# Two of the four head copies of a key group made by ScalarE instead of VectorE, in the first attention layer

## The chip, the cores and the metric

The program runs on all eight cores of one Trainium2 chip. Each core has TensorE (PE: matrix multiplies, with PEld for its weight loads), VectorE (DVE), ScalarE (ACT), GpSimd (POOL), SyncE (SP) and DMA queues. The metric is the device time in microseconds of the slowest core for one launch; lower is better. The time of a launch is a little more than the profiled span of the slowest core, which runs from its first to its last instruction.

## The reference, cut to what matters

Two transformer layers on x of 32 x 128 x 128 (batches, tokens, features). Each layer has a cross-attention on a second tensor `ctx` and then a feed-forward block. The first layer's attention is the part that matters here:

```
qh = (layernorm(x) @ Wq.T + bq)  -> 16 heads of 8 features
kh = (ctx @ Wk.T + bk)           -> 16 heads of 8 features
vh = (ctx @ Wv.T + bv)           -> 16 heads of 8 features
scores = qh . kh / sqrt(8);  attn = softmax(scores);  out = attn @ vh
x = x + out @ Wo.T + bo
```

The first feed-forward block quantises activations by a maximum over all batches, so every core computes the first layer's attention for all 32 batches; the second layer is then computed by each core for four batches of its own.

## The kernel before, in words

**Groups and steps.** The 32 batches are handled in 8 groups (`c`, in the code "chunks") of CB = 4 batches. The function `layer(L)` writes one instruction stream for each engine, and each stream is an unrolled loop over steps `s` (from -12 to 37 in the first layer). Step `s` computes the scores of batch `s`, and around them later stages of earlier batches: the transposed scores and exponentials of batch `s - 3` (`scores_T`, `probs`), the product with the values of batch `s - 4` (`product_v`, `turn_out`), the normalised output of `s - 5` (`normalise`, `turn_normed`, `keep_out_F`) and its projection and residual for `s - 6` (`project_out`, `residual`). The order within a step is fixed by hand in each stream; an engine runs its stream strictly in order, and semaphores tie the streams together.

**Pieces.** Once in four steps each group goes through four "pieces": K (step 4c-5), V (4c-4), the transposed normalised x, XT (4c-3), and Q (4c-2). For each, TensorE computes it into bank 5 of PSUM (`piece`, lines 532 to 545), and ScalarE copies it out in the same step (`keep_piece`: HL for K and Q at line 742, VR for V at line 750, XNT at line 731). For K and Q, VectorE makes the low half one step later (`make_low`, line 863), and TensorE's next piece waits for that.

**Spreading the keys over the heads.** `scores` contracts over 32 rows, which hold four heads, with the keys of one head at a time nonzero. KD has four copies of a group's keys (128 x 512, f16), each multiplied by one column of `head_mask`. `spread_k` on VectorE (lines 866 to 875) makes all four copies in step 4c-2, after the second maxima of that step; groups 0 and 8 are made at other steps in the same way. Group 1 alone is spread by ScalarE (`spread_second_k`, lines 754 to 760, in step 1). The copies are read from step 4c on (`scores`, line 569). GpSimd waits in step 4c-2 (`spread_done`) until the copies are made before it normalises x for the next group.

**ScalarE's order within a step** is: `probs(t, 0)`, `probs(t, 1)`, `keep_maxima`, `keep_out_T`, `probs(t, 2)`, `store_maxima`, `keep_piece`, `keep_out_F`, `probs(t, 3)`, with t = s - 3. **TensorE's order** is: `scores(s, 0)`, `scores_T(t, 0)`, `project_out`, `scores_T(t, 1)`, `turn_maxima`, `product_v`, `scores(s, 1)`, `scores_T(t, 2)`, the piece, `scores_T(t, 3)`, `turn_normed`, `turn_out`. The transposed scores have two banks, so `scores_T(t, g)` waits for the exponential two before it (line 583); so `scores_T(t, 1)` of a step waits for `probs(t, 3)` of the step before. **VectorE's order** is: `normalise`, `maxima(s, 0)`, `make_low`, `residual`, statistics, `maxima(s, 1)`, statistics, `spread_k`, `chunk_max`. `turn_maxima` on TensorE waits for `normalise` of the same step (the output OQ, line 884), because they share a bank. All scores from batch 3 on use one pair of banks, so `scores(s, h)` waits for the maxima before it (line 894).

Of the kernel before, what the change touches and what calls it, by code (L numbers as in the profile page):

```python
# [25 lines left out]
ACT = mybir.ActivationFunctionType  # L26
# [8 lines left out]
HG = 4  # L35
NG = H // HG
CB = 4
# [41 lines left out]
def build(nc, x, ctxT, w, consts, outT):  # L79
    ds = bass.ds  # L80
    with ExitStack() as top:
        def sb(name, shape, dt=F32):
            return top.enter_context(nc.sbuf_tensor(name, shape, dt))

        def sem(name):
            return top.enter_context(nc.semaphore(name))
# [28 lines left out]
        HL = sb("HL", [P, 2, 4, CT], F16)  # L115
        KD = sb("KD", [P, 2, HG, CT], F16)
# [60 lines left out]
        q_hi, q_lo, k_hi, k_lo = range(4)  # L177
# [23 lines left out]
        K_PIECE, V_PIECE, XT_PIECE, Q_PIECE = range(4)  # L201
# [6 lines left out]
        def layer(L):  # L208
# [5 lines left out]
            first = L == 0  # L214
            nb = B if first else OB
            chunks = nb // CB
# [8 lines left out]
            else:  # L225
                PIECES = []
            order = {(c, p): n for n, (_, c, p) in enumerate(PIECES)}
            at_step = {}
            for step, c, p in PIECES:

                at_step.setdefault(step, []).append((c, p))
            LOWS = [(c, p) for _, c, p in PIECES if p in (K_PIECE, Q_PIECE)]
            low_order = {cp: n for n, cp in enumerate(LOWS)}
            START = -12 if first else 0
# [10 lines left out]
            def load_x(eng, n):  # L245
                eng.dma_start(X[:, CB * n:CB * (n + 1), :],
                              x[CB * n:CB * (n + 1)].rearrange("b s d -> s b d")).then_inc(x_in[n], 16)
# [14 lines left out]
            def q_slot(c):  # L262
                return c % 2
# [4 lines left out]
            with ExitStack() as own:  # L268
# [11 lines left out]
                if first:  # L280
# [9 lines left out]
                    act_spread = sem("k_spread_by_act")  # L290
# [3 lines left out]
                piece_mm, kept, low = (sem(f"{n}_{t}") for n in ("piece_mm", "piece_kept", "low_made"))  # L294
                stored_q = [sem(f"q_stored{u}_{t}") for u in range(2)]
                prob_in = [sem(f"probs_operands_loaded{u}_{t}") for u in range(2)]
                s_mm, maxed = sem(f"scores_ready_{t}"), sem(f"maxima_taken_{t}")
# [7 lines left out]
                otz = sem(f"out_bank_zeroed_{t}")  # L305
                root = sem(f"own_root_{t}") if first else None
                NPROB = (1 if first else 0) + HG

                def wait(eng, semaphore, value):
                    if value > 0:  # L310
                        eng.wait_ge(semaphore, value)

                def alive(b):
                    return 0 <= b < nb

                def spread_done(eng, c):

                    if c == 1:
                        eng.wait_ge(act_spread, 1)
                    else:  # L320
                        eng.wait_ge(spread, c + 1 - (c > 1))

                def late(s):

                    return not first and s == nb

                with nc.Block() as block:
                    @block.sync
                    def _(sp):
# [74 lines left out]
                        if first:  # L404

                            load_k(chunks)
                            u = q_slot(chunks)
                            sp.wait_ge(prob_in[u], 16 * (NPROB * (chunks // 2) + 1))

# [109 lines left out]
                    def _(pe):  # L519
# [53 lines left out]
                        def scores_T(b, g):  # L573
# [10 lines left out]
                            if g == 0:  # L584
                                if b % CB == 0:
                                    pe.wait_ge(prob_in[u], 16 * NPROB * (c // 2 + 1))
                                pe.wait_ge(m_in[b % 2], 16 * (b // 2 + 1))
# [136 lines left out]
                    def _(act):  # L724
# [26 lines left out]
                                                     src.rearrange("p (m d) -> p m d", d=DK))  # L751
                            ins.then_inc(kept, 1)

                        def spread_second_k():

                            act.wait_ge(kept, order[1, K_PIECE] + 1)
                            for h in range(HG):
                                ins = nc.scalar.activation(KD[:, 1, h, :], HL[:, 1, k_hi, :], ACT.Copy,
                                                           scale=head_mask[:, h:h + 1])
                            ins.then_inc(act_spread, 1)  # L760

                        def probs(b, g):
                            act.wait_ge(st_mm, b * NG + g + 1)

                            wait(act, pv, 2 * (b - 2) + g // 2 + 1)
                            nc.scalar.activation(PT[:, b % 2, g, :], bank[2 + g % 2], ACT.Exp, scale=SCALE).then_inc(exped, 1)  # L766

                        def keep_maxima(b):
                            act.wait_ge(m_turned, b + 1)

                            wait(act, m_in[b % 2], 16 * (b // 2))
                            nc.scalar.mul(MT[:, b % 2, :], bank[6][0:H, 0:S], -1.0 / MSCALE).then_inc(m_kept, 1)

                        def store_maxima(b):
                            u, tok = q_slot(b // CB), slice(b % CB * S, (b % CB + 1) * S)
                            act.wait_ge(m_kept, b + 1)
                            if first and b in (0, CB):
                                act.wait_ge(zeroed[u], 1)
                            act.dma_start(QD[u][MROW:MROW + 1, :, :, tok].rearrange("p g h t -> p (g h) t"),
                                          MT[:, b % 2, :]).then_inc(m_in[b % 2], 16)  # L780

                        def keep_out_T(b):
                            act.wait_ge(pv, 2 * b + 2)
                            wait(act, turned, b - 1)
                            nc.scalar.copy(OT[:, b % 2, :], bank[4][:, 0:2 * S]).then_inc(ot_kept, 1)  # L785

                        def keep_out_F(b):
                            act.wait_ge(of_turned, b + 1)
                            wait(act, proj, b - 1)
                            nc.scalar.copy(OF[:, b % 2, :], bank[7][:, 0:S]).then_inc(of_kept, 1)  # L790
# [23 lines left out]
                        for s in range(START, LAST):  # L814
                            t_, o = s - TL, s - TL - 1
                            if first and s in X_BY_ACT:
                                load_x(act, 2 + X_BY_ACT.index(s))
                            if alive(t_):
                                probs(t_, 0)
                                probs(t_, 1)  # L820
                            if alive(s - 1) and not late(s):
                                keep_maxima(s - 1)
                            if alive(o):
                                keep_out_T(o)
                            if alive(t_):
                                probs(t_, 2)
                            if late(s):
                                keep_maxima(s - 1)
                            if alive(s - 1):
                                store_maxima(s - 1)  # L830
                            for c, p in at_step.get(s, []):
                                keep_piece(c, p)
                            if first and s == 1:
                                spread_second_k()
                            if first and s == -5:
                                act.wait_ge(biases_mm, 1)
                                nc.scalar.copy(BO[:, :, :], bank[7][:, 0:2 * D]).then_inc(biases_made, 1)
                                act.wait_ge(clips_in, 16 * len(clip_loads))
                                nc.scalar.activation(SIG[:, :], clips[:, :], ACT.Exp, scale=-1.0).then_inc(expd, 1)
                            if alive(o - 1):  # L840
                                keep_out_F(o - 1)
                            if alive(t_):
                                probs(t_, 3)
# [4 lines left out]
                    def _(dve):  # L848
# [17 lines left out]
                        def spread_k(c):  # L866

                            u = q_slot(c)
                            dve.wait_ge(kept, order[c, K_PIECE] + 1)
                            if c >= 2:  # L870
                                dve.wait_ge(s_mm, 2 * (c - 1) * CB)
                            for h in range(HG):
                                ins = nc.vector.tensor_scalar(KD[:, u, h, :], HL[:, u, k_hi, :], head_mask[:, h:h + 1],  # L873
                                                              None, ALU.mult)
                            ins.then_inc(spread, 1)
# [156 lines left out]
        def packed_parts(first_column, matrices, layer):  # L1032

            return [part[:, first_column:first_column + 2 * D * matrices].rearrange("p (n l d) -> p n l d", n=matrices, l=2)
                    [:, :, layer, :] for part in (packed, consts["packed"])]
# [424 lines left out]
        def moe():  # L1460
# [18 lines left out]
            with ExitStack() as own:  # L1479
# [44 lines left out]
                with nc.Block() as block:  # L1524
# [157 lines left out]
                    def _(dve):  # L1682
# [86 lines left out]
                        for j in BY_DVE:  # L1769
# [3 lines left out]
                                 for u in range(2)] for n in "kq")  # L1773

        layer(0)
        ffn()
        layer(1)
# [49 lines left out]
```

## Time and profile before

| | |
|---|---|
| median of 3 runs | 297.53 us (297.01 to 329.96) |
| the profiled execution's own time | 297.81 us |
| span of its slowest core (core 1) | 296.0 us |
| spans of the eight cores | 292.5 to 296.0 us |
| busy on the slowest core | PE 266.1 us (90%), DVE 234.8 (79%), ACT 192.3 (65%), POOL 155.1 (52%) |
| starts of the first layer's first and last maximum (line 894) on core 1 | 17.20 and 154.45 us |

The profiled execution took 1.8 us more than the span of its slowest core. Start times in the rows below are counted from the start of the core's span. A mean busy share over the whole span mixes the first layer's attention with two feed-forward blocks; for the change only the stretch of the first attention counts.

### The profile page before, as it was taken

To read this page: it belongs to the slowest core of one execution; us is meant where nothing else is said; L and a number is where in the kernel's file an instruction comes from. 1 tells how busy PE (TensorE), PEld (TensorE's weight loads), DVE (VectorE), ACT (ScalarE), POOL (GpSimd) and SP (SyncE) were. 2 spreads that over 40 slices of the span, in tenths; PEclk is the share of its full clock that TensorE was granted. 3 is DMA by queue.
4 is the path that set the end of the run, shared out by engine and by line. 5 is a ranking of instruction groups with operands and counts; after the bars stand their busy time and mean duration, and the time that the engine had idled before them with its cause. 6 is when DMAs were issued, how large, how long until landed. Compare 5 with 4: busy or idle time off the path is not lost. (4 is left out here: it accounts for less than half of the span.)

```text
span 296.0 us, 7024 instructions; the slowest of 8 cores (292.5 to 296.0 us)
## 1 busy us (share of the span) xinstructions
PE 266.1 (90%) x2440; PEld 165.2 (56%) x2440; DVE 234.8 (79%) x573; ACT 192.3 (65%) x404; POOL 155.1 (52%) x213
## 2 busy tenths in 40 slices
PE   8899997999999999999998877674779898999995
PEld 8764554766666576665655574221763367644442
DVE  4679885999999999999998974999659425788663
ACT  6327784787788788787877549996213572556653
POOL 8168629018979697897692413555037001206771
PEclk9999997999999999999999999999599999999999
DMA  6865575825475745556320000000003000000000
GB/s 132 220 134 164 150 160 159 193 61 155 102 218 127 189 143 144 158 156 179 110 57 3 1 2 0 1 0 0 2 1 107 4 0 2 3 0 0 0 3 35
DMA packets 26005, 24.27 MB, mean 82 GB/s; under 512 B 4145, under 2 KB 23794, under 8 KB 25970
## 3 DMA queue, kind: packets, MB, share of 16 engines
q1 hardware_dynamic: 21072, 18.91, 24.1%
q0 software_dynamic: 1008, 3.34, 4.8%
q10 hardware_dynamic: 3890, 1.57, 2.3%
q8 instruction: 20, 0.33, 0.5%
q14 instruction: 15, 0.12, 0.2%
HBM read 16.33 MB, written 7.34 MB: 80 GB/s over the span
## 5 line engine op out<-in xcount | busy, mean ns | idle before, releaser
L894 DVE TENSOR_REDUCE M<-PS 128x8 bf16<-128x1024 f32 x72 | 87.2, 1216 | 7.5 <-PE PS L569 6.7
L766 ACT ACTIVATE PT<-PS 128x512 f32<-128x512 f32 x144 | 82.6, 600 | 13.9 <-PE PS L588 12.3
L588 PE MATMUL PS<-QDW,KPB 97*128 97x512 f16 x144 | 54.7, 388 | 2.2 <-DMA QDW<-MT 2.0
L615 PE MATMUL PS<-PT,VR 128*25 128x128 f32 x1152 | 39.8, 278 | 0.0
L1070 PE MATMUL PS<-onesf 128*128 128x128 f32 x224 | 34.5, 304 | 3.9 <-PEq L1232 2.1
L1070 PEld LDWEIGHTS PS<-onesf 128*128 128x128 f32 x224 | 30.8, 214 | 6.4 <-issue 4.3
L615 PEld LDWEIGHTS PS<-PT,VR 128*25 128x25 f32 x1152 | 30.1, 105 | 2.4 <-issue 1.7
L569 PE MATMUL PS<-KD,HL 32*128 32x512 f16 x144 | 28.1, 388 | 1.4 <-DVE M L894 1.4
L1522 POOL TENSOR_TENSOR HLE<-HE,HH 128x512 f16<-128x512 f32 x15 | 17.3, 1158 | 19.2 <-ACT HH L1638 19.0
L426 POOL TENSOR_TENSOR NWT<-MV,CONST 128x4 f32<-128x4 f32 x14 | 2.8, 197 | 44.0 <-DVE KD L873 24.5
L588 PEld LDWEIGHTS PS<-QDW,KPB 97*128 97x128 f16 x144 | 13.4, 97 | 21.8 <-issue 19.3
L154 POOL TENSOR_TENSOR RSTD<-VAR,CONST 128x3 f32<-128x3 f32 (+2 forms) x5 | 3.9, 774 | 39.2 <-DVE VAR L149 38.3
L785 ACT COPY OT<-PS 128x256 f32<-128x256 f32 x36 | 13.4, 372 | 16.4 <-PE PS L615 16.4
L882 DVE RECIPROCAL REC<-PS 128x16 f32<-128x16 f32 x36 | 9.1, 253 | 15.6 <-PE PS L627 15.2
L627 PEld LDWEIGHTS PS<-packed,OT 128*128 128x128 f32 x144 | 19.1, 191 | 3.7 <-ACT OT L785 1.3
L627 PE MATMUL PS<-packed,OT 128*128 128x72 f32 x144 | 20.7, 265 | 0.4 <-ACT OT L785 0.2
L742 ACT ACTIVATE HL<-PS,packed 128x512 f16<-128x512 f32 x17 | 11.7, 687 | 12.0 <-PE PS L536 8.4
L1437 ACT ACTIVATE SL<-PS,SWX 128x512 f32<-128x512 f32 (+1 forms) x24 | 16.7, 762 | 0.0
L1383 PE MATMUL PS<-XQ,WGT 128*128 128x512 bf16 (+1 forms) x24 | 9.5, 397 | 7.2 <-ACT XQ L1428 3.6
L569 PEld LDWEIGHTS PS<-KD,HL 32*128 32x128 f16 x144 | 6.8, 91 | 15.7 <-issue 6.8
L642 PE MATMUL PS<-packed,OF 128*128 128x128 f32 x72 | 14.7, 286 | 0.4 <-ACT OF L790 0.4
L1696 DVE TENSOR_TENSOR HU<-PS,SLE 128x512 f32<-128x512 f32 x17 | 11.5, 689 | 4.4 <-PE PS L1528 4.2
(227 smaller groups left out, 597.5 us busy)
## 6 DMA issues: line engine op xcount, KB each, us to landing
k_scratch<-HL SPq DMA_DIRECT2D x27, 128.0 KB, 2.9
q_scratch<-HL SPq DMA_DIRECT2D x27, 128.0 KB, 3.9
KPB<-k_scratch SPq DMA_DIRECT2D x9, 384.0 KB
QDW<-q_scratch SPq DMA_DIRECT2D x36, 96.0 KB
CX<-in_ctxT SPq DMA_DIRECT2D x9, 256.0 KB, 4.8
X<-in_x SPq DMA_DIRECT2D x6, 256.0 KB, 5.5
w_raw<-in_w POOLq DMA_DIRECT2D x6, 256.0 KB, 5.0
w_raw<-in_w POOLq DMA_DIRECT2D x3, 320.0 KB, 3.6
```

The costliest lines, as they stand in the source:

```text
L569: ins = nc.tensor.matmul(bank[at + k], HL[rows, u, q_hi, tok], KD[rows, u, :, tok], start=first, stop=True, tile_position=(rows.start, 0))
L588: nc.tensor.matmul(bank[2 + g % 2], KP[u][0:MROW + 1, g, tok], QD[u][0:MROW + 1, g, :, tok], start=first, stop=True).then_inc(st_mm, 1)
L615: ins = nc.tensor.matmul(bank[4][32 * c:32 * c + VS, half * S:(half + 1) * S], values[:, start:start + VS], PT[:, b % 2, n // HG, n % HG * ...
L627: ins = nc.tensor.matmul(bank[6][:, half * NP * VW:(half + 1) * NP * VW], OT[:, b % 2, half * S:(half + 1) * S], used_rows, start=True, st ...
L642: nc.tensor.matmul(bank[7][:, S:S + D], OF[:, b % 2, :], WO[:, L, :], start=True, stop=True).then_inc(proj, 1)
L742: ins = nc.scalar.activation(HL[:, u, part, :], src, ACT.Identity, bias=bqk[:, weights, bias:bias + 1])
L766: nc.scalar.activation(PT[:, b % 2, g, :], bank[2 + g % 2], ACT.Exp, scale=SCALE).then_inc(exped, 1)
L785: nc.scalar.copy(OT[:, b % 2, :], bank[4][:, 0:2 * S]).then_inc(ot_kept, 1)
L894: nc.vector.tensor_reduce(M[:, b % 2, 2 * HG * half:2 * HG * (half + 1)], PS[:, at:at + 1024].rearrange("p (h t) -> p h t", t=S), AX.X, AL ...
L1070: nc.tensor.matmul(at, onesf[:, :], onesf[:, :], start=True, stop=True)
L1437: nc.scalar.activation(SL[0:rows, m % RING, :], bank[m % 2][0:rows, :], ACT.Silu, scale=SWX[0:rows, i:i + 1]).then_inc(silu, 1)
L1522: return engine.tensor_tensor(HL[:, j % SLOTS, :], hidden(j), HH[:, j % SLOTS, :], ALU.subtract)
```

## The change

ScalarE's `spread_second_k` becomes `spread_k(c, heads)`. For group 1 it does what it did. For groups 2 to 7 it makes two of the four copies: head 2's in step 4c-4 and head 3's in step 4c-3, each after the step's `keep_piece` and before `keep_out_F` and `probs(t, 3)`, and counts the second one in `act_spread`. VectorE makes heads 0 and 1 for these groups, in step 4c-2 as before. Groups 0 and 8 are as before. Whoever waits for a group's copies (`spread_done`: TensorE, GpSimd, and ScalarE's `keep_piece`) waits for both semaphores in groups 2 to 7.

```diff
+                BY_ACT = 2
                 def spread_done(eng, c):
 
-                    if c == 1:
-                        eng.wait_ge(act_spread, 1)
-                    else:
+                    if 0 < c < chunks:
+                        eng.wait_ge(act_spread, c)
+                    if c != 1:
                         eng.wait_ge(spread, c + 1 - (c > 1))
...
-                        def spread_second_k():
-
-                            act.wait_ge(kept, order[1, K_PIECE] + 1)
-                            for h in range(HG):
-                                ins = nc.scalar.activation(KD[:, 1, h, :], HL[:, 1, k_hi, :], ACT.Copy,
+                        def spread_k(c, heads):
+
+                            u = q_slot(c)
+                            act.wait_ge(kept, order[c, K_PIECE] + 1)
+                            if c >= 2:
+                                act.wait_ge(s_mm, 2 * (c - 1) * CB)
+                            for h in heads:
+                                ins = nc.scalar.activation(KD[:, u, h, :], HL[:, u, k_hi, :], ACT.Copy,
                                                            scale=head_mask[:, h:h + 1])
-                            ins.then_inc(act_spread, 1)
+                            return ins
...
                             if first and s == 1:
-                                spread_second_k()
+                                spread_k(1, range(HG)).then_inc(act_spread, 1)
+                            for c in range(2, chunks if first else 0):
+                                for n in range(BY_ACT):
+                                    if s == 4 * c - 4 + n:
+                                        ins = spread_k(c, [HG - BY_ACT + n])
+                                        if n == BY_ACT - 1:
+                                            ins.then_inc(act_spread, 1)
...
-                            for h in range(HG):
+                            for h in range(HG - BY_ACT if 2 <= c < chunks else HG):
                                 ins = nc.vector.tensor_scalar(KD[:, u, h, :], HL[:, u, k_hi, :], head_mask[:, h:h + 1],
                                                               None, ALU.mult)
```

## Rows read from the trace of the kernel before

**Rows 1.** The page: busy by engine; granted clock in 40 slices of 7.4 us.

```profile
PE 266.1 (90%) x2440; PEld 165.2 (56%) x2440; DVE 234.8 (79%) x573; ACT 192.3 (65%) x404; POOL 155.1 (52%) x213
...
PEclk9999997999999999999999999999599999999999
```

**Rows 2.** Cores: us from first to last instruction, mean granted clock.

```profile
core 1: 296.0 us, clock 0.982
...
core 6: 295.2 us, clock 0.977
```

**Rows 3.** Windows of core 1: stretch, us, busy and instructions by engine, clock, DMA.

```profile
45.00:50.00 5.00, 3.88 (x41) 2.41 (x42) 2.47 (x6) 1.71 (x4) 4.45 (x9) 0.66 0.71 206
...
100.00:120.00 20.00, 19.84 (x249) 13.00 (x247) 19.43 (x49) 15.74 (x37) 16.07 (x28) 1.00 0.57 163
```

**Rows 4.** Timeline of ACT, core 1, steps 16 and 17: start, us, line, tiles.

```profile
90.56 0.63 ACT L750 COPY VR<-PS 128x512 f32<-128x512 f32 x1 [0.32 <-PE PS L541]
91.07 0.28 ACT L790 COPY OF<-PS 128x128 f32<-128x128 f32 x1
91.22 0.63 ACT L766 ACTIVATE PT<-PS 128x512 f32<-128x512 f32 x1
...
94.60 0.58 ACT L731 COPY XNT<-PS 128x512 f32<-128x512 f32 x1
...
95.24 1.21 ACT L766 ACTIVATE PT<-PS 128x512 f32<-128x512 f32 x2
```

**Rows 5.** Timeline of PEld, core 1, the weight loads of `scores_T(t, 1)` behind them.

```profile
91.90 0.10 PEld L588 LDWEIGHTS PS<-QDW,KPB 97*128 97x128 f16 x1
...
95.91 0.10 PEld L588 LDWEIGHTS PS<-QDW,KPB 97*128 97x128 f16 x1
```

**Rows 6.** Timeline of ACT, core 1, group 1's four copies and the instruction after.

```profile
24.29 2.56 ACT L758 ACTIVATE KD<-HL,packed 128x512 f16<-128x512 f16 x4
26.75 0.25 ACT L772 ACTIVATE MT<-PS 16x128 f16<-16x128 f32 x1
```

**Rows 7.** Timeline of DVE, core 1: group maximum of step 17, group 5's spread in step 18.

```profile
95.02 0.65 DVE L915 TENSOR_REDUCE CMX<-X 128x1 f32<-128x512 f32 x1
...
99.17 1.11 DVE L873 TENSOR_SCALAR KD<-HL,packed 128x512 f16<-128x512 f16 x4
...
100.20 0.25 DVE L882 RECIPROCAL REC<-PS 128x16 f32<-128x16 f32 x1
100.48 0.29 DVE L884 TENSOR_TENSOR OQ<-PS,REC 128x128 f32<-128x128 f32 x1
```

**Rows 8.** Timeline of PE, core 1, `scores_T` and what follows it, steps 18 to 20.

```profile
96.31 0.22 PE L600 MATMUL PS<-packedb,M 128*16 128x128 bf16 x1
...
100.45 0.39 PE L588 MATMUL PS<-QDW,KPB 97*128 97x512 f16 x1
100.92 0.22 PE L600 MATMUL PS<-packedb,M 128*16 128x128 bf16 x1
...
102.37 0.39 PE L588 MATMUL PS<-QDW,KPB 97*128 97x512 f16 x1
102.66 1.10 PE L536 MATMUL PS<-CX,packed 128*128 128x512 f32 x2
...
105.19 0.39 PE L588 MATMUL PS<-QDW,KPB 97*128 97x512 f16 x1
105.51 0.22 PE L600 MATMUL PS<-packedb,M 128*16 128x128 bf16 x1
...
106.86 0.39 PE L588 MATMUL PS<-QDW,KPB 97*128 97x512 f16 x1
107.09 1.09 PE L541 MATMUL PS<-packed,CX 128*128 128x128 f32 x8
```

**Rows 9.** Timeline of PE, core 1, two waits: in step 3, and in step 7.

```profile
28.86 0.39 PE L569 MATMUL PS<-KD,HL 32*128 32x512 f16 x2 [0.70 <-DVE M L894]
...
46.12 0.38 PE L588 MATMUL PS<-QDW,KPB 97*128 97x512 f16 x1 [2.04 <-DMA QDW<-MT]
```

## The prediction

> **What bounds the kernel now.** I read the page first. TensorE is busy for 90% of the span, VectorE for 79% and ScalarE for 65% [rows 1]. Those are averages over four blocks, so I took the windows of the first attention next. In a stretch of 20 us in its middle TensorE is busy for 19.84 us, VectorE for 19.43 and ScalarE for 15.74 [rows 3]. Two engines are full, and the third looks as if it had 4.3 us in 20 to give. The reader should not stop there. Every engine runs its stream in order, so the question is whether ScalarE's free time lies where the change puts work, and what stands behind that work.
>
> The timelines answer it. In step 16 ScalarE copies the V piece (VR, line 750, at 90.56), then OF at 91.07, then runs `probs(t, 3)` from 91.22 for 0.63 us, to 91.85 [rows 4]. TensorE's weight load of the next step's `scores_T(t, 1)` starts at 91.90 [rows 5], 0.05 us behind that exponential, for which it waits by the code. In step 17 it is the same: the exponential that starts at 95.24 is one of a row of two lasting 1.21 us [rows 4]; with about 0.6 us for one it ends near 95.86, and the weight load starts at 95.91 [rows 5]. So the stretch from the piece through ScalarE's copy, OF and `probs(t, 3)` back to TensorE has no slack in just these two steps. ScalarE's free time lies ahead of that stretch, as in the 0.32 us that it waits for the V piece [rows 4].
>
> VectorE also holds TensorE up, in small amounts. In the step behind the spread, TensorE's `turn_maxima` (line 600) starts 0.47 us after the `scores_T` before it (100.45 to 100.92), where it takes 0.32 us one step later (105.19 to 105.51) [rows 8]. It waits for OQ, which ends at 100.77 because the four copies stand before it from 99.17 to 100.20 [rows 7].
>
> **The change part by part.** There are six groups, 2 to 7.
>
> *Removed from VectorE:* two of four copies in each group. Four take 1.03 us, from 99.17 to 100.20 [rows 7], so one takes 0.26 and two take 0.51. This only helps where TensorE waits for VectorE behind it. The OQ wait is 0.15 us a group (0.47 less 0.32). The K piece of the same step starts 0.29 us after its `scores_T` (102.37 to 102.66), where the V piece takes 0.23 (106.86 to 107.09) [rows 8]; it waits for the low half that VectorE makes after the spread: 0.06 us. These two give 0.21 us. A third wait is in the step before: 0.40 us from the `scores_T` at 95.91 to `turn_maxima` at 96.31 [rows 5, 8], 0.08 over the 0.32. It comes from the group maximum CMX [rows 7], which stands ahead of OQ there in groups 4 to 7 only. It goes too, not because of VectorE's relief but because TensorE will arrive later than VectorE. So the gain is 6 x 0.21 + 4 x 0.08 = 1.6 us.
>
> *Added to ScalarE:* one copy in step 4c-4 and one in step 4c-3. The nearest row is the same operation on group 1: four copies and then the next instruction, 24.29 to 26.75, so 0.61 us a copy [rows 6]. Both come behind `keep_piece` and ahead of OF and `probs(t, 3)`, in the stretch without slack. Each therefore delays TensorE's `scores_T(t, 1)` by 0.61 us, and everything behind it in TensorE's stream: `turn_maxima`, `product_v`, `scores(s, 1)`, and through those VectorE's maxima. The second copy comes on top of the first, since by then ScalarE follows TensorE, later by the same 0.61. Twelve copies: 12 x 0.61 = 7.3 us. The bounds: 0 if each hid in ScalarE's waits, 7.3 if none does. I take the upper end, as both exponentials are followed at 0.05 us. It is lessened only by the waits above, counted already.
>
> *The Trainium skill* has a rule against this: "ScalarE: Activation LUTs", section "Rules for kernel authors", puts a multiplication on VectorE, which by the page is up to about 3x faster for one 16-bit source. Here the ratio of the rows is 0.61 to 0.26, or 2.4. By the page's 3 the added copies would cost, as an estimate, 9.3 us in place of 7.3.
>
> *The new waits.* ScalarE waits for the K copy, its own of the step before, and for all scores of group c - 2, the last of which TensorE made in the step before. Both are fulfilled. TensorE, GpSimd and ScalarE wait for the second semaphore, which is raised in step 4c-3; they ask in step 4c-2 or later. Nothing new queues behind these. GpSimd is let go 0.5 us sooner relative to the step, and its result is needed two steps later: no gain. DMA issues are not moved on any queue; SP's store of K waits only for its own pieces. Nothing is costed there. If ScalarE's maxima rows (QDW from MT), issued a little later with the rest, became late, `scores_T(t, 0)` would show it.
>
> *Core 1 is a special case.* In step 7 its TensorE waits 2.04 us for a DMA [rows 9], and the granted clock there falls to 0.66 in the 5 us from 45 [rows 3]. Group 2's two copies come in steps 4 and 5, just before, so their 1.2 us would be taken out of this wait. Core 1 then pays 12 x 0.61 less 1.2, less 1.6: 4.5 us, and ends at 296.0 + 4.5 = 300.5. Core 6 has 295.2 us [rows 2] and, taken without such a wait, pays 7.3 - 1.6 = 5.7: 300.9. The slowest core's span becomes about 300.9.
>
> *The sum.* The profiled execution took 297.81 us, 1.8 over its span. So I get 300.9 + 1.8 = 302.7. A few hundredths may come back in each group beyond the waits named, since a waiting weight load also delays the matmul behind it (line 536's pair); I take 302.5. That is 4.7 over the profiled execution and 5.0, or 1.7%, over the median of 297.53.
>
> **The rivals.**
>
> *Relief of VectorE pays.* VectorE is full at 19.43 of 20 us [rows 3], and the copies hide in ScalarE's waits. "Perfetto Trace Analysis" of the Trainium skill, section "Optimizing Scalar/DVE Operations", says that with a saturated VectorE it may make sense to move work to ScalarE. Here it would take away the waits of 0.21 us a group, 1.3 us in all, and at most the full 0.51 us a group, 3.1 us. That gives 294.7 to 296.5 us, say 296. It needs an exponential that TensorE doesn't wait for; the 0.05 us of both steps speaks against it. Chance 0.12. This is the case that ends on the other side, not slower.
>
> *Half hides.* TensorE's own stream may reach one of the two weight loads at the same moment as the exponential, with the 0.05 us a coincidence, and XNT starts in step 17 without a wait for its piece [rows 4]. If so much slack lay there that one copy of each pair cost nothing, the cost is 6 x 0.61 - 1.6 = 2.1 us: 299.6. Chance 0.13.
>
> *Worse than the sum.* TensorE now stops for 0.6 us twelve times. If the clock fell in such stops as it did on core 1, each fall would cost up to 5 x 0.34 = 1.7 us [rows 3]. Against it: a wait of 0.70 us in step 3 [rows 9] stands in the fourth slice of the clock line, which is at 9, its top digit [rows 1]. One fall on the slowest core, or the gain of 1.6 us missing, gives 304.3. Chance 0.13, with two falls or both together at 306.
>
> *The change doesn't do what it says:* fewer copies moved than twelve. The loops give exactly steps 4c-4 and 4c-3 for groups 2 to 7; I leave no chance for it of its own.
>
> **How the numbers follow.** The forecast has 0.62, its own range being 301.0 to 304.0 (the recovery of 1.6 us may be doubled or missing on a core without the long wait). The predicted time is 302.5. For 8 in 10 the range reaches down to 298.8, into the half-hidden case, and up to 304.2, which leaves out the relief case and most of the worse one. What 2% is of the median, 5.95 us, is about what a measurement of this kernel tells from no change: over 303.5 is slower, under 291.6 faster. Slower: 0.13 from the worse case and some 0.1 from the forecast's upper end, 0.22. Faster than 291.6: only if removing 3 us of VectorE's work gave double, 0.01. Within: 0.77.
>
> **What would show it.** Right: line 758 has 16 instructions of about 0.7 us and line 873 has 20; the weight loads of `scores_T(t, 1)` in steps 4c-3 and 4c-2 start 0.05 us after the exponential and now show an idle time before them of about half a microsecond; the four steps of a group grow by 0.9 to 1.0 us; `turn_maxima` starts 0.32 us behind `scores_T` in every step; VectorE's waits for line 569 grow; the end of the first attention comes 5 to 6 us later on the cores without the DMA wait, and nothing after it changes. Wrong: the group's period unchanged, or `scores_T(t, 1)` waiting in only one of the two steps, or the added time found outside these steps.

## The result

The change made the kernel slower by a little over one per cent. The median of its runs is 301.88 us against 298.12 before, and the ratio of the compared runs is 1.0117, with a 95% interval of 1.0066 to 1.0168; executions in which a whole die ran disturbed are left out of the ratios. A second measurement of the same kernel, with more rounds (e10 below), gives 1.0119 [1.0057, 1.0182]. By the ratio that is 3.5 us slower (the two medians differ by 3.8), where 5.0 (1.7%) was forecast.

The first thing to look at is the table of cores, since the metric is that of the slowest one.

```profile
core 4: 297.9 us, clock 0.983
core 5: 299.4 us, clock 0.983
core 6: 301.1 us, clock 0.971
```

Core 6 is the longest, by 1.7 us, and the change did not do that. Its first four steps, which come ahead of the first copy that ScalarE makes for groups 2 to 7, took 17.40 us, and 14.34 on each of the other seven cores. A window of that core (columns as in [rows 3]) shows where: the granted clock was 0.66 in the 10 us from 15. Core 4, without this, is the one to read the change from.

```profile
15.00:25.00 10.00, 9.35 (x41) 5.98 (x39) 5.41 (x11) 1.67 (x4) 7.73 (x11) 0.66 0.62 144
```

Next the windows of core 4 in the middle of the attention, to set beside the second of [rows 3].

```profile
100.00:120.00 20.00, 19.67 (x246) 12.40 (x244) 18.37 (x44) 16.54 (x38) 15.82 (x27) 1.00 0.55 157
```

VectorE was relieved as meant and now has gaps; TensorE has gaps that it did not have (19.67 us busy in 20, where core 4 had 19.92 before). The granted clock is 1.00, here and on every core from 60 to 150 us, so the new gaps are not paid for with clock.

Where TensorE waits is in two timelines of core 4: first ScalarE in step 16, with the V piece of group 5, then TensorE's weight loads in steps 17 and 18, each behind one of the two copies. They answer to [rows 4, 5].

```profile
89.14 0.63 ACT L751 COPY VR<-PS 128x512 f32<-128x512 f32 x1 [0.33 <-PE PS L542]
89.66 0.71 ACT L762 ACTIVATE KD<-HL,packed 128x512 f16<-128x512 f16 x1
90.28 0.25 ACT L794 COPY OF<-PS 128x128 f32<-128x128 f32 x1
```

```profile
90.58 0.30 PEld L643 LDWEIGHTS PS<-packed,OF 128*128 128x128 f32 x2 [0.40 <-ACT OF L794]
91.08 0.10 PEld L589 LDWEIGHTS PS<-QDW,KPB 97*128 97x128 f16 x1 [0.20 <-ACT PT L770]
...
95.15 0.30 PEld L643 LDWEIGHTS PS<-packed,OF 128*128 128x128 f32 x2 [0.49 <-ACT OF L794]
95.65 0.10 PEld L589 LDWEIGHTS PS<-QDW,KPB 97*128 97x128 f16 x1 [0.20 <-ACT PT L770]
```

The copy stands between VR and OF and moves OF and the exponential behind it by 0.62 us (89.66 to 90.28). The reader should see both releasers: `project_out` (line 643) waits for OF first, 0.40 and 0.49 us, and `scores_T(t, 1)` (line 589) for `probs(t, 3)` after it, 0.20 us. The prediction had all of it, about half a microsecond, ahead of `scores_T(t, 1)`.

The gain is in TensorE's timeline of step 19, core 4, the step behind VectorE's copies, to set beside [rows 8].

```profile
100.01 0.39 PE L589 MATMUL PS<-QDW,KPB 97*128 97x512 f16 x1
100.33 0.22 PE L601 MATMUL PS<-packedb,M 128*16 128x128 bf16 x1
100.34 1.09 PE L616 MATMUL PS<-PT,VR 128*25 128x128 f32 x32
...
101.68 0.39 PE L589 MATMUL PS<-QDW,KPB 97*128 97x512 f16 x1
101.90 1.02 PE L537 MATMUL PS<-CX,packed 128*128 128x512 f32 x2
102.77 0.38 PE L589 MATMUL PS<-QDW,KPB 97*128 97x512 f16 x1
```

`turn_maxima` now follows 0.32 us behind `scores_T`, where it took 0.47. `product_v` follows 0.01 us behind that (100.33 to 100.34). In the kernel before it followed 0.12 behind. Neither that row nor the one of the `scores_T` behind the K piece was in the prediction:

```profile
100.92 0.22 PE L600 MATMUL PS<-packedb,M 128*16 128x128 bf16 x1
101.04 1.07 PE L615 MATMUL PS<-PT,VR 128*25 128x128 f32 x32
...
103.60 0.38 PE L588 MATMUL PS<-QDW,KPB 97*128 97x512 f16 x1
```

The K piece starts 0.22 us behind its `scores_T` (0.29 before) and takes 0.87 to the next one (102.66 to 103.60 before, 0.94).

The period of a group is read most easily from VectorE's copies. On core 4 before and after, two starts each, groups 4 and 5:

```profile
79.15 1.11 DVE L873 TENSOR_SCALAR KD<-HL,packed 128x512 f16<-128x512 f16 x4
...
96.80 1.11 DVE L873 TENSOR_SCALAR KD<-HL,packed 128x512 f16<-128x512 f16 x4
```

```profile
80.49 0.58 DVE L883 TENSOR_SCALAR KD<-HL,packed 128x512 f16<-128x512 f16 x2
...
98.73 0.58 DVE L883 TENSOR_SCALAR KD<-HL,packed 128x512 f16<-128x512 f16 x2
```

A group took 17.65 us and takes 18.24, 0.59 more; the prediction had 0.9 to 1.0. The same figures come back on every core, within 0.01 us, in groups without a wait for a DMA (from step 20 to 24 it is 18.32 or 18.33 on all eight), so this period is a far finer gauge than the time of the slowest core, and the experiments are read by it. From the first maximum of batch 0 to that of batch 31 ("the loop" below) the median core took 132.4 us before and 136.3 with the change: 3.9 us more, where the prediction had 5.7. Between the shortest loops, with next to no wait for a DMA, it is 4.2 (132.0 and 136.2). The span behind that maximum did not change (144.9 and 144.8 us).

### The profile page after: what moved, and what is told of

It reads as the page before. It is cut to its first block and busy times, and to the rows that moved or that the text cites. A ratio compares the mean times of both kernels' runs of the same rounds, so it can differ in the third digit from the quotient of the medians.

```text
span 301.1 us, 7047 instructions; the slowest of 8 cores (295.9 to 301.1 us)
## 1 busy us (share of the span) xinstructions
PE 272.4 (90%) x2440; PEld 168.1 (56%) x2440; DVE 231.7 (77%) x561; ACT 199.4 (66%) x416; POOL 155.1 (52%) x213
## 5 line engine op out<-in xcount | busy, mean ns | idle before, releaser
L1080 PE MATMUL PS<-onesf 128*128 128x128 f32 x224 | 37.5, 322 | 3.9 <-PEq L1242 2.1
L616 PE MATMUL PS<-PT,VR 128*25 128x128 f32 x1152 | 39.0, 274 | 0.0
L1080 PEld LDWEIGHTS PS<-onesf 128*128 128x128 f32 x224 | 33.7, 231 | 6.8 <-issue 4.7
L616 PEld LDWEIGHTS PS<-PT,VR 128*25 128x25 f32 x1152 | 29.2, 103 | 2.1 <-issue 1.7
L643 PE MATMUL PS<-packed,OF 128*128 128x128 f32 x72 | 15.9, 303 | 2.1 <-ACT OF L794 1.4
L643 PEld LDWEIGHTS PS<-packed,OF 128*128 128x128 f32 x72 | 12.3, 193 | 6.8 <-ACT OF L794 6.0
```

What stands on the lines that cost most here:

```text
L616: ins = nc.tensor.matmul(bank[4][32 * c:32 * c + VS, half * S:(half + 1) * S], values[:, start:start + VS], PT[:, b % 2, n // HG, n % HG * ...
L643: nc.tensor.matmul(bank[7][:, S:S + D], OF[:, b % 2, :], WO[:, L, :], start=True, stop=True).then_inc(proj, 1)
L1080: nc.tensor.matmul(at, onesf[:, :], onesf[:, :], start=True, stop=True)
```

## The experiments

**Added work alone, and relief alone.** The change has two halves, and they can be run apart.

e1_act_only: ScalarE's copies go to a tile of their own, VectorE makes all four.

```diff
-                                ins = nc.scalar.activation(KD[:, u, h, :], HL[:, u, k_hi, :], ACT.Copy,
+                                ins = nc.scalar.activation(KD[:, u, h, :] if c == 1 else KDX[:, :], HL[:, u, k_hi, :],
...
-                            for h in range(HG - BY_ACT if 2 <= c < chunks else HG):
+                            for h in range(HG):
```

> ScalarE makes its twelve copies into a tile of its own that nobody reads; VectorE makes all four copies of every group as before. So this has the added work without the relief. Theory (place): the copies stand in the stretch from the piece to probs(t, 3), and each delays TensorE's next scores_T(t, 1) by 0.54 to 0.59 us; the relief of VectorE gave back 0.39 us a group. Then a group takes 17.65 + 1.13 - 0.18 = 18.6 us against 18.25 with the change, and the kernel is 5.5 to 6 us slower than before. Rival (half hidden): the relief is worth nothing and each copy costs only 0.3 us; then this is as slow as the change, +4 us.

The ratio was 1.0257 [1.0161, 1.0354], or 4.8 to 10.5 us, too wide to tell more than that it is slower; its profiled execution took 303.05 us. The period, from VectorE's timeline on core 4:

```profile
80.98 1.11 DVE L884 TENSOR_SCALAR KD<-HL,packed 128x512 f16<-128x512 f16 x4
...
99.61 1.11 DVE L884 TENSOR_SCALAR KD<-HL,packed 128x512 f16<-128x512 f16 x4
```

It is 18.63 us: 0.98 more than before. TensorE's `scores_T(t, 0)` to `scores_T(t, 1)` took 0.99 us in step 17 (90.97 to 91.96) and 1.09 in step 18 (95.44 to 96.53), against 0.45 and 0.48 in the kernel before (91.51 to 91.96 and 95.43 to 95.91 on core 1; 0.45 and 0.49 on core 4). So the copies cost 0.54 and 0.60 us, and 0.18 us of waits in step 18 go in return.

```profile
90.97 0.39 PE L590 MATMUL PS<-QDW,KPB 97*128 97x512 f16 x1
...
91.96 0.39 PE L590 MATMUL PS<-QDW,KPB 97*128 97x512 f16 x1
...
95.44 0.39 PE L590 MATMUL PS<-QDW,KPB 97*128 97x512 f16 x1
...
96.53 0.39 PE L590 MATMUL PS<-QDW,KPB 97*128 97x512 f16 x1
```

e2_relief_only: VectorE makes two copies, and ScalarE none for groups 2 to 7.

```diff
-                    if 0 < c < chunks:
-                        eng.wait_ge(act_spread, c)
+                    if c == 1:
+                        eng.wait_ge(act_spread, 1)
...
-                            for c in range(2, chunks if first else 0):
-                                for n in range(BY_ACT):
-                                    if s == 4 * c - 4 + n:
...
```

> VectorE makes two of four copies for groups 2 to 7 and nobody makes the other two (the scores of heads 2 and 3 of each half are then computed from old keys). So this has the relief without the added work. Theory: TensorE's waits in the step behind the spread go (0.15 before turn_maxima, 0.11 before product_v, 0.06 and 0.07 at the K piece), 0.39 us a group: 6 x 0.39 = 2.3 us faster than before. Rival (half hidden): no gain, 0 us.

```profile
77.50 0.58 DVE L877 TENSOR_SCALAR KD<-HL,packed 128x512 f16<-128x512 f16 x2
...
94.76 0.59 DVE L877 TENSOR_SCALAR KD<-HL,packed 128x512 f16<-128x512 f16 x2
```

The period is 17.26 us, 0.39 less than before, as the theory has it. The two halves add up: 17.65 + 0.98 - 0.39 = 18.24, the change's own period. "Half hidden" is out: the added work costs about 1.0 us a group and the relief gives 0.4 back. But the time of the slowest core did not move (0.9999 [0.9961, 1.0038]); the expected 2.3 us did not come, and more is said of that behind e5.

**The place.** If the cost comes from the stretch between piece and `probs(t, 3)`, the same copies should be nearly free elsewhere in the same steps. e3_before_outT moves the loop ahead of `keep_out_T(o)`, e5_after_probs behind `probs(t, 3)`. Nothing else changes.

```diff
+                            for c in range(2, chunks if first else 0):
+                                for n in range(BY_ACT):
+                                    if s == 4 * c - 4 + n:
...
                             if alive(o):
                                 keep_out_T(o)
```

> The change, with ScalarE's copies in the same steps but ahead of keep_out_T, where ScalarE waited 0.3 us for product_v and after it 0.22 us for scores_T(t, 2). Theory (place): 0.61 us of copy fits into 0.3 + 0.22 + the 0.3 before the piece, so nothing of it reaches probs(t, 3), and the relief stays: a group takes 17.3 us, the kernel is 1.5 to 2.5 us faster than before. Rival (amount): ScalarE's added work costs its time wherever it stands; +4 us like the change.

> The change, with ScalarE's copies in the same steps but at the end of the step, after probs(t, 3). Theory (place): TensorE's scores_T(t, 1) is let go at once; the copy delays probs(t, 0) and probs(t, 1) of the next step, which TensorE needs only 1.6 us later, and is absorbed by the waits before keep_out_T and probs(t, 2): 1 to 2.5 us faster than before. Rival (amount): +4 us like the change.

ScalarE's timeline of e3, core 4, step 16:

```profile
85.47 0.70 ACT L762 ACTIVATE KD<-HL,packed 128x512 f16<-128x512 f16 x1
86.08 0.34 ACT L789 COPY OT<-PS 128x256 f32<-128x256 f32 x1
86.45 0.60 ACT L770 ACTIVATE PT<-PS 128x512 f32<-128x512 f32 x1
...
87.38 0.63 ACT L751 COPY VR<-PS 128x512 f32<-128x512 f32 x1 [0.33 <-PE PS L542]
```

The copy has taken up the waits ahead of OT and of the third exponential, which carry none now, and VR again waits 0.33 us for its piece: nothing of the 0.61 us is left when the tight stretch begins. The period of both kernels is 17.26 us in most groups and 17.35 from step 20 to 24 (for e3, VectorE's copies start at 78.73 and 95.98), 0.98 us below the change in either. The ratios are 0.9965 [0.9928, 1.0002] and 0.9964 [0.9927, 1.0001]: the loss of 1.2% is gone. A gain of the slowest core, some 1 us by these ratios, is not shown, as both intervals just reach 1; nor are the 1.5 us or more that e3 was expected to give. The rival "amount" is out; ScalarE does the same work in all three.

**Why the slowest core gains less than its period.** Over the compared runs the median span of all cores was 293.7 us before, and 291.9 for e2, 292.0 for e3 and 291.8 for e5: 1.7 to 1.9 us less. The median of the slowest core's span was 295.7 before and 296.0, 294.6 and 294.9. In the traces the long cores show one of two things: a wait of about 1 us for the operands' DMA, such as this one in e3, core 5, or the lowered clock of the first steps as on core 6 above (e3's core 5 has both).

```profile
86.95 0.38 PE L589 MATMUL PS<-QDW,KPB 97*128 97x512 f16 x1 [0.93 <-DMA QDW<-MT]
```

After step 8, the profiled execution before had no such wait over 0.45 us on any core, the change four, all at 58 to 60 us, e2 five and e3 two. The eight cores give eight chances for one, and the slowest counts. Whether a shorter period causes more of them can't be told from one trace of each; the shortest one, e9 below, had none in its trace.

**How much relief is used.** e4_one_late and e6_one_early set `BY_ACT = 1`: one copy by ScalarE in step 4c-4, three by VectorE, at the change's place and at e3's. e7_all_early has all four on ScalarE, one a step, at e3's place.

```diff
-                BY_ACT = 2
+                BY_ACT = 1        # e4 at the change's place, e6 ahead of keep_out_T
+                BY_ACT = 4        # e7, ahead of keep_out_T; VectorE spreads groups 0 and 8 only
```

> The change with one copy by ScalarE instead of two: head 3's, in step 4c-4 at the change's place; VectorE makes three. Theory (place): one delay of 0.54 us a group instead of 0.54 + 0.59; VectorE's OQ and low half come 0.26 us sooner, just enough to end all 0.39 us of waits behind the spread; and the 0.18 us behind the group maximum go where there is one, as TensorE is late. A group takes 17.65 + 0.54 - 0.39 - 0.18 = 17.6 us, against 18.25 with two copies and 17.65 before; the kernel is within 0.7 us of before. Rival (amount, half hidden): half of the change's loss, +2 us.

> One copy by ScalarE in step 4c-4, ahead of keep_out_T; VectorE makes three. Theory: VectorE's relief is worth 0.39 us a group and no more, and 0.26 us of it is enough: a group takes 17.26 us as with two copies moved, and the kernel is as fast as that one, 1 us faster than before on the slowest core. Rival (relief in proportion): half the gain, a group takes 17.45 us.

> All four copies of groups 2 to 7 by ScalarE, one in each of the steps 4c-4 to 4c-1, ahead of keep_out_T; VectorE makes none of them. Theory: behind the relief TensorE is the bound, so the further 0.51 us taken from VectorE give nothing; and ScalarE has room for one copy a step at this place: a group takes 17.26 to 17.4 us, as with two. Rival (VectorE was the bound): a group gets shorter again, by up to 0.5 us, to 16.8. Rival (amount): ScalarE now is late with probs(t, 3), a group over 17.7.

| kernel | copies by ScalarE, place | group, us | ratio, interval |
|---|---|---|---|
| e4_one_late | 1, before OF | 17.94 | 1.0052 [1.0024, 1.0081] |
| e6_one_early | 1, before OT | 17.39 | 0.9910 [0.9866, 0.9953] |
| e7_all_early | 4, before OT | 17.26 to 17.34 | 0.9896 [0.9814, 0.9979] |

(The group is the median of the cores for groups between steps 12 and 24, from the starts of the first maximum of a step.) Two of these expectations missed. e6 gives 0.26 us, neither the full 0.39 nor the half (0.20). TensorE's timeline of e4 on core 4 shows the reason, and e6 has the same distances in step 19 (steps 18 and 19):

```profile
93.57 0.39 PE L589 MATMUL PS<-QDW,KPB 97*128 97x512 f16 x1
93.97 0.22 PE L601 MATMUL PS<-packedb,M 128*16 128x128 bf16 x1
94.09 1.07 PE L616 MATMUL PS<-PT,VR 128*25 128x128 f32 x32
...
98.10 0.39 PE L589 MATMUL PS<-QDW,KPB 97*128 97x512 f16 x1
98.42 0.22 PE L601 MATMUL PS<-packedb,M 128*16 128x128 bf16 x1
98.44 1.08 PE L616 MATMUL PS<-PT,VR 128*25 128x128 f32 x32
```

In step 19 `turn_maxima` and `product_v` wait no more (0.32 and 0.02): 0.25 us are back. The 0.13 us at the K piece stayed, in e4 and in e6: it starts 0.28 us behind its `scores_T` and takes 0.93 to the next one. In step 18 the waits behind the group maximum are still there, 0.40 and 0.12. I had counted them as gone. My reading is that the first copy delays TensorE and with it VectorE's maxima, so the group maximum is late by as much; only the change's second copy delays TensorE behind it. No run tests that alone. With both corrections a group is 17.65 + 0.54 - 0.25 = 17.94, as measured. e7 shows the other end: VectorE freed of the other two copies as well gives nothing more, so TensorE is the bound behind 0.39 us, as expected, and at the right place ScalarE has room for a copy in every step.

**The last waits for VectorE.** e8_max_moved is e3 with the group maximum moved from the end of steps 13, 17, 21, 25 and 29 to the middle of the next step; e9_all_early_max_moved is e7 with the same move.

```diff
+                            for c in range(chunks - 1 if first else 0):
+                                if 4 * c + CB + TL + 6 < nb and s == 4 * c + CB + TL + 7:
+                                    chunk_max(c)
                             if alive(s):
                                 maxima(s, 1)
```

> Two copies by ScalarE ahead of keep_out_T as in e3_before_outT, and VectorE's group maximum (CMX, 0.57 us) moved from the end of the steps 13, 17, 21, 25, 29 to the middle of the next step, ahead of the second maxima. Theory: in step 4c-2 TensorE still waits 0.07 us before turn_maxima and 0.11 before product_v because CMX stands ahead of OQ; at the new place VectorE has time until TensorE needs the bank, so a group takes 17.08 us where it took 17.26, as the groups without a maximum do: 0.7 us less in all. Rival: the moved maximum delays the second maxima and with them scores of the next step; no gain or a loss.

> e7_all_early with the group maximum moved as in e8_max_moved. Theory: the move alone ended 0.18 us of waits in step 4c-2 and brought back about as much in step 4c-1, because VectorE's two copies then came too late for OQ and the low half; without those copies nothing is late, TensorE waits for VectorE nowhere in a group, and a group takes 17.1 us (17.65 - 0.39 - 0.18). That is 3.3 us less than before in the loop of one core; the slowest core gains less of it, as DMA waits of single cores decide it. Rival: the moved maximum costs as much elsewhere again; a group takes 17.26 us as in e7_all_early.

e8 stayed at 17.26 us a group (ratio 0.9927 [0.9893, 0.9960]); its theory missed and its rival was nearer. TensorE's timeline on core 4, steps 18 and 19:

```profile
91.69 0.39 PE L589 MATMUL PS<-QDW,KPB 97*128 97x512 f16 x1
92.00 0.22 PE L601 MATMUL PS<-packedb,M 128*16 128x128 bf16 x1
92.02 1.09 PE L616 MATMUL PS<-PT,VR 128*25 128x128 f32 x32
...
97.74 0.39 PE L589 MATMUL PS<-QDW,KPB 97*128 97x512 f16 x1
98.03 1.10 PE L537 MATMUL PS<-CX,packed 128*128 128x512 f32 x2
98.97 0.38 PE L589 MATMUL PS<-QDW,KPB 97*128 97x512 f16 x1
```

The waits of step 18 went (0.31 and 0.02), and the K piece of step 19 is late again (0.29, then 0.94). The wait was handed on, since VectorE's two copies follow the moved maximum. In e9 no copies follow it:

```profile
92.71 0.39 PE L589 MATMUL PS<-QDW,KPB 97*128 97x512 f16 x1
93.03 0.22 PE L601 MATMUL PS<-packedb,M 128*16 128x128 bf16 x1
93.04 1.08 PE L616 MATMUL PS<-PT,VR 128*25 128x128 f32 x32
...
98.73 0.39 PE L589 MATMUL PS<-QDW,KPB 97*128 97x512 f16 x1
98.96 1.02 PE L537 MATMUL PS<-CX,packed 128*128 128x512 f32 x2
```

A group takes 17.08 us, as expected: 17.65 - 0.39 - 0.18. The ratio is 0.9901 [0.9862, 0.9940], 295.57 against 299.17 us by the medians: this kernel is faster than the one before by 1%, and than the change by 2%.

**The change again**, unedited, with five rounds beside e9.

> The change itself once more beside e9_all_early_max_moved, to have its loss on the slowest core with a narrower interval. Theory: a group takes 18.23 to 18.33 us, the loop of a core is 4 us longer than before, and the time of the slowest core 3.5 to 4.5 us over before.

Ratio 1.0119 [1.0057, 1.0182], or 3.6 us; the medians of all runs, 301.2 against 299.17 us, differ by only 2.0, which the interval holds; groups of 18.23 and 18.32 us, and 136.2 us from the first to the last batch. All eight cores lie between 297.1 and 299.4 us here, and none shows the slow start that core 6 had. The interval did not get narrower.

## Why the prediction was right, and where its terms were off

**What bounds the kernel: right.** TensorE, released by ScalarE, was what the copies delayed. The two rows of the 0.05 us [rows 4, 5] decided it. That ScalarE was busy for less than 16 of 20 us said nothing about the place; e3 and e5 show that the same work costs a group nothing outside the stretch (17.26 us, as in e2, which leaves the work out). The path has one step more than the prediction gave it: OF holds `project_out` first, and `scores_T(t, 1)` queues behind that.

**Added copies, 12 x 0.61 = 7.3 us: the mechanism right, the size 0.5 us too large.** The copy itself moves ScalarE by 0.62 us, but TensorE by 0.54 and 0.60. In step 17 the matmul of `scores_T(t, 1)` had started 0.06 us behind its weight load before (at 91.96, below, where the load started at 91.90 [rows 5]), behind two of the projection, and it now starts with its load; that much of the delay fell into slack. 6 x (0.54 + 0.60) = 6.8 us. TensorE's timeline of the kernel before, core 1:

```profile
91.51 0.39 PE L588 MATMUL PS<-QDW,KPB 97*128 97x512 f16 x1
91.73 0.39 PE L642 MATMUL PS<-packed,OF 128*128 128x128 f32 x2
91.96 0.38 PE L588 MATMUL PS<-QDW,KPB 97*128 97x512 f16 x1
```

**Relief, 6 x 0.21 = 1.3 us: mis-sized.** It is 6 x 0.39 = 2.3 us. The two waits that I counted, 0.15 and 0.06, were there to the hundredth. Left out were 0.11 us ahead of `product_v` and 0.07 in the K piece; e2, which has the relief alone, shows that all 0.39 go with it. That a matmul which is held up also holds the weight loads queued behind it is how I read the two; the prediction named that for line 536 and gave it "a few hundredths". The reading is argued, and it does not fit everywhere: in step 19 of e8 `product_v` is 0.06 us behind a `turn_maxima` that is on time (0.32).

**The group maximum's wait, 4 x 0.08 = 0.3 us: mis-sized in the same way.** It is 0.18 (0.07 and 0.11), so 0.7 us. The sum of the three as measured is 6.8 - 2.3 - 0.7 = 3.8 us, and the loop grew by 3.9 on the median core and by 4.2 between the shortest loops. Of what remains, 0.09 us is a late K copy on ScalarE in step 19 (0.16 us behind its matmul instead of 0.04), which makes step 20 longer on the cores of the change, e10, e3 and e5, and not in e1 or e2; step 27 is 0.08 longer in the same four. The cause of both is open.

**Core 1: missed.** No core of the changed kernel had the 2 us wait in step 7 that was to absorb the first two copies, nor in e10, and the profiled spans of core 1 say nothing of the change. Such a wait is an accident of single executions: it comes back at the same place, 2.2 us on core 6 in e4 and 1.6 on core 1 in e7, behind one copy at the change's place and behind none there.

**The slowest core's span, 300.9: near 301.1 for the wrong reason.** The other seven cores came out at 295.9 to 299.4, as a loop longer by 3.9 and not 5.7 us makes them; the slowest one lost 3 us in its first steps besides. That this made up for the 1.8 us by which the forecast of the loop was too long is luck. The profiled execution, with that core, took 302.92 us, and two others 300.83 and 300.71. So the predicted 302.5 lies only 0.6 over the median of 301.88, while the forecast of the difference, 5.0, was 1.4 times the measured 3.5.

**The signs it named.** The counts held: line 762 shows 16 copies on ScalarE and line 883 shows 20 on VectorE. So did `turn_maxima` at 0.32 us, and VectorE's waits for the scores grew (line 904 for line 570, 4.9 to 11.3 us in all on core 4). Three sizes missed: the group grew by 0.59 us and not by 0.9 to 1.0, the loop by 3.9 and not by 5 to 6, and the idle time right before the load of `scores_T(t, 1)` is 0.20 us and not half a microsecond. The new waits, GpSimd and the DMA queues, put at nothing, add nothing that these traces show, unless the open 0.09 and 0.08 us are theirs.

```profile
L762 ACT ACTIVATE KD<-HL,packed x16: 711/722/725, 23.9 to 130.8; 128x512 f16<-128x512 f16 x16
...
L883 DVE TENSOR_SCALAR KD<-HL,packed x20: 283/346/349, 11.6 to 159.6; 128x512 f16<-128x512 f16 x20
```

**The rivals.** "Relief pays" was wrong about this kernel, and e3 shows that a group gets shorter by it (17.26 against 17.65 us) once the copies stand elsewhere. "Perfetto Trace Analysis" in the Trainium skill, section "Optimizing Scalar/DVE Operations", says that moving some work to ScalarE may make sense when VectorE is saturated; here that depends on the place (0.9965 against 1.0117 for the same copies). "Half hides" is out by e1 and e2, which add up. The total alone could not have told: the loop's 3.9 us lies midway between that rival's 2.1 and the forecast's 5.7. "Worse than the sum" is out: from 60 to 150 us the granted clock stayed at 1.00 on every core, through eight delays of 0.54 to 0.60 us, in which TensorE's matmul rows stand idle for 0.1 to 0.2 us. The ratio of 2.4 between the engines' copies held too, 0.62 us against 0.26 [rows 7]; "ScalarE: Activation LUTs" of the Trainium skill, section "Rules for kernel authors", has up to about 3 for bf16.

## What to carry to other kernels

Free time of an engine is not free where you put the work. Ahead of moving work to an in-order engine, read its stretch between the instruction it waits for and the one that somebody waits for; if the follower starts within a few hundredths of a microsecond, what is put in between is paid nearly in full (here 0.54 and 0.60 us of 0.62), and the same work a few instructions earlier or later, across one of the engine's waits, may cost nothing. And when a wait is taken away, measure what follows the waiting instruction too; here that was nearly as much again as the wait (0.18 us to 0.21).

## What the runs showed of the hardware

Here most matmuls that started late passed on more than their own delay: `product_v` behind a late `turn_maxima` started 0.11 us later than behind a punctual one (0.12 against 0.01 us), and a K piece with a late weight load took 0.94 us to the next matmul instead of 0.87. Why is not shown. Eight delays of TensorE of 0.54 to 0.60 us between 60 and 150 us left the granted clock at 1.00 on every core. One core of the change lost 3 us in the first four steps, with a clock of 0.66 in the 10 us from 15, and one or two cores in the traces of five experiments took the same 3 us more for these steps (17.4 us against 14.3), which come ahead of all that the kernels differ in.
